# Second batch's stack loads issued by the attention blocks, and a rewritten fp4 rounding

## The chip, the cores and the metric

The kernel is one program on one core of a Trainium2 chip. TensorE (PE) multiplies, VectorE (DVE) and ScalarE (ACT) work elementwise, GpSimd (POOL) helps, and SyncE (SP) issues DMA transfers. The engines run their own instruction streams in order and meet at semaphores. The metric is the device time of one execution in microseconds (us); lower is better.

## The reference, cut to what matters

Eight residual layers on 2048 tokens of 128 features: linear attention, an fp4 network, a wide attention, a mixture of experts, a block-masked attention with 16 heads of 8, a ternary network, a causal rotary attention with 16 heads of 8, and another mixture of experts. The change touches the second, the fifth and the seventh. In the second, weights, inputs and hidden values are all rounded to a grid of eight sizes, by blocks of 16:

```python
_GRID = [0.0, 0.5, 1.0, 1.5, 2.0, 3.0, 4.0, 6.0]
_MID = [0.25, 0.75, 1.25, 1.75, 2.5, 3.5, 5.0]
scale = max(max(abs(xb)) / 6.0, 1e-12)          # of each block of 16
idx = searchsorted(_MID, abs(xb / scale))
q = _GRID[idx] * sign(xb) * scale
h = silu(fp4_linear(x, w_gate)) * fp4_linear(x, w_up); out = fp4_linear(h, w_down)
```

The two attentions compute `softmax(q k^T * scale) v` for each head, the one with masks of 64x64 blocks and a threshold on the block maxima, the other causal and with rotated q and k.

## The kernel before, in words

The layers run one behind the other. Each step of a layer is a `Block`: five instruction streams, and a barrier of all engines at its end, so the next block starts when the last engine has run out of instructions, SP included. A DMA that SP has issued need not have landed for that; only a wait makes an engine stay.

**The fp4 network** (`fp4_mlp`, profile lines 1130 to 1286) has six rounding jobs of `quantise_fp4`: the weights (1120 elements in each partition), the whole normed input (2048), and the hidden values `h` of four token groups (1408 each). One job on DVE is: the block maximum (L1104), two small steps on the 70 to 128 scales (L1106, L1108), the division (L1110, into `size`), then, after ACT has made the absolute value of `size` (L1097), comparisons with the seven midpoints: two that start the chains (L1114, L1115), five that add to them (L1120), one that joins the chains (L1123), one with the sign (L1125), and the product with the scale (L1127). All buffers are f32. PE then transposes the rounded tiles, ACT copies them out of PSUM (L1241, L1250), and PE multiplies. Between two jobs on `h` DVE makes the next group's four products `silu(gate) * up` (L1260), for which PE (L1212, L1215) and ACT (L1232) go in turns with DVE through two buffers; `add` (L1269) brings a finished group into the residual `x_res`. The order in each engine is the order of the code.

**The preparations** (`blocked_prepare` for layer five, `narrow_prepare` for layer seven) project q and k in four chunks of 512 tokens (two for each of the two batches), split each into three bf16 parts (`parts`, on DVE for q and on POOL for k), store the parts to a scratch tensor in DRAM (six DMAs for a chunk), and read them back in another layout into the stacks `q_stack` and `k_stack` (16 DMAs for a batch). SP does this in one stream: stores of chunks 0 and 1, loads of batch 0, stores of chunks 2 and 3, a wait for the stores, loads of batch 1:

```python
for k in range(2):
    for half in range(2):
        sp.wait_ge(written[k][half], 16 * runs * (b + 1))
```

**The attentions** (`blocked_attention`, `causal_attention`) go through eight groups of four heads ("quads"), four for each batch. The first matmul of quads 0, 2, 4 and 6 waits for one of four semaphores `stacked[0]` to `stacked[3]`, each of which counts eight of the loads. Both open with a stretch in which PE makes score tiles and DVE takes their maxima (L2500, L1844), before ACT's exponentials begin. `blocked_attention` keeps the values of six quarters in the buffers `ut`.

Of the kernel before, what the change touches and what calls it, by code (L numbers as in the profile page):

```python
# [7 lines left out]
F32 = mybir.dt.float32  # L8
BF16 = mybir.dt.bfloat16
# [4 lines left out]
P = 128  # L14
# [4 lines left out]
BANK = 512  # L19
# [1066 lines left out]
def quantise_fp4(dve, act, src, dst, blocks, bufs, step, signs_ready, at, n):  # L1086
# [5 lines left out]
    signs, size, big, small = views["signs"], views["size"], views["big"], views["small"]  # L1092
    if act is not None:
        act.wait_ge(step, at + 1)
        act.activation(signs, src, ACT.Sign).then_inc(signs_ready, 1)
        act.wait_ge(step, at + 4)
        act.activation(size, size, ACT.Abs).then_inc(signs_ready, 1)  # L1097
        return
# [15 lines left out]
    dve.tensor_scalar(big, size, 5.0, 2.0, ALU.is_gt, ALU.mult).then_inc(step, 1)  # L1114
    dve.tensor_scalar(small, size, 1.75, None, ALU.is_gt).then_inc(step, 1)  # L1115
    now = at + 6
    for chain, mids in ((big, (3.5, 2.5)), (small, (1.25, 0.75, 0.25))):
        for mid in mids:
            dve.wait_ge(step, now)
            dve.scalar_tensor_tensor(chain, size, mid, chain, ALU.is_gt, ALU.add).then_inc(step, 1)  # L1120
            now += 1
    dve.wait_ge(step, now)
    dve.scalar_tensor_tensor(small, big, 2.0, small, ALU.mult, ALU.add).then_inc(step, 1)  # L1123
    dve.wait_ge(step, now + 1)
    dve.scalar_tensor_tensor(small, small, 0.5, signs, ALU.mult, ALU.mult).then_inc(step, 1)  # L1125
    dve.wait_ge(step, now + 2)
# [6 lines left out]
def fp4_mlp(nc, c, w):  # L1133
# [6 lines left out]
    total = down_at + hidden  # L1140
    with ExitStack() as ctx:
# [3 lines left out]
        def sb(what, shape):  # L1145
            return c.sbuf(ctx, f"fp4_{what}", shape)

        bufs = {k: sb(k, [P, TOKENS]) for k in ("signs", "size", "big", "small")}
# [14 lines left out]
        w_in = blocked(w[:, :])  # L1163
        x_in = blocked(c.xn[:, :, :].rearrange("p t d -> p (t d)"))

        def jobs(g):

            if g == 0:
                return w_in, w_in, total // 16
            if g == 1:  # L1170
                return x_in, x_in, TOKENS // 16
            hh = h[g % 2][:, :, :].rearrange("p t f -> p (t f)")
            return blocked(hh), blocked(hh), TPC * hidden // 16

        @block.tensor
        def _(pe):
# [7 lines left out]
            pe.wait_ge(step, 2 * FP4_STEPS)  # L1184
            for t in range(TILES):
                mm = pe.transpose(c.bank(4 + t // TPC)[:, t % TPC * P:(t % TPC + 1) * P], c.xn[:, t, :], c.ident[:, :])
                if t % TPC == TPC - 1:
                    mm.then_inc(turned, 1)
            pe.wait_ge(copied, 3 + CHUNKS)

            def tail(g):

                pe.wait_ge(step, (3 + g) * FP4_STEPS)
# [14 lines left out]
            for g in range(CHUNKS):  # L1208
                for j in range(TPC):
                    t = g * TPC + j  # L1210
                    wait_from(pe, gate_act, t - 1)
                    pe.matmul(c.bank(t % 2)[:, 0:hidden], c.xt[:, t * P:(t + 1) * P], wt[:, 0, 0:hidden],  # L1212
                              start=True, stop=True).then_inc(gate_done, 1)
                    wait_from(pe, h_ready, t - 1)
                    pe.matmul(c.bank(2 + t % 2)[:, 0:hidden], c.xt[:, t * P:(t + 1) * P], wt[:, 1, 0:hidden],  # L1215
                              start=True, stop=True).then_inc(up_done, 1)
                if g:
                    tail(g - 1)
# [3 lines left out]
        def _(act):  # L1222
            def signs_of(n):
                src, dst, blocks = jobs(n)
                quantise_fp4(None, act, src, dst, blocks, bufs, step, signs, n * FP4_STEPS, n)
# [12 lines left out]
            signs_of(1)  # L1238
            for g in range(CHUNKS):
                act.wait_ge(turned, 2 + g)  # L1240
                act.copy(c.xt[:, g * BANK:(g + 1) * BANK], c.bank(4 + g)).then_inc(copied, 1)  # L1241
            gates(0)
            for g in range(CHUNKS):
                signs_of(g + 2)
# [8 lines left out]
        def _(dve):  # L1253
            def products(g):
                wait_from(dve, h_turned, tiles_h * (g - 1))
                for j in range(TPC):
                    t = g * TPC + j
                    dve.wait_ge(gate_act, t + 1)
                    dve.wait_ge(up_done, t + 1)
                    dve.tensor_tensor(h[g % 2][:, j, :], c.bank(2 + t % 2)[:, 0:hidden], gated[t % 2][:, :],  # L1260
                                      ALU.mult).then_inc(h_ready, 1)
            def quantise(n):
                src, dst, blocks = jobs(n)
                quantise_fp4(dve, None, src, dst, blocks, bufs, step, signs, n * FP4_STEPS, n)
# [1643 lines left out]
```

## Time and profile before

| | us |
|---|---|
| median of 3 runs (2299.62 to 2306.74) | 2301.79 |
| profiled execution, whole | 2307.08 |
| profiled execution, span from first to last instruction | 2305.2 |

| engine | busy us | share of the span |
|---|---|---|
| PE | 1764.3 | 77% |
| DVE | 1460.1 | 63% |
| ACT | 1054.6 | 46% |
| POOL | 162.3 | 7% |

The shares are averages over eight layers with different limits; what a change in one layer is worth has to be read in that layer's stretch. The fp4 network lies at 137 to 304 us, the preparation of layer five ends at 1079 us, that of layer seven at 1787 us.

### The profile page before, as it was taken

What the parts mean: (1) busy time and instruction counts of PE and PEld (TensorE: products, weight loads), DVE (VectorE), ACT (ScalarE), POOL (GpSimd) and SP (SyncE); (2) the same over time, 40 slices, a digit from 0 to 9 for tenths busy, and PEclk for the clock granted to TensorE, in tenths of its full rate; (3) what the DMA queues carried; (4) which work ended last, traced back from release to release, by engine and by line L of the source; (5) the groups of instructions that cost most, each with busy time, mean ns of one, the idle gap of its engine ahead of it and who ended that gap; (6) DMA issues with size and microseconds to landing.
All of it is one profiled execution on the core that took longest, in us unless ns stands there. A gap on an engine that the chain in (4) does not pass through costs nothing. (4 is left out here: it accounts for less than half of the span.)

```text
span 2305.2 us, 43260 instructions
## 1 busy us (share of the span) xinstructions
PE 1764.3 (77%) x17447; PEld 983.5 (43%) x17447; DVE 1460.1 (63%) x2776; ACT 1054.6 (46%) x1909; POOL 162.3 (7%) x143
## 2 busy tenths in 40 slices
PE   4724368998999489974588888888583688886998
PEld 2512234444444256642144444454352344434665
DVE  4477855665666567775977777760325877743666
ACT  2122225664666322232287777778320266673221
POOL 0000000111121110031000000000023000000000
PEclk8756678999999689986599999999786599996999
DMA  1000000000000000018000000000107200000001
GB/s 36 0 0 0 0 27 1 1 1 1 1 1 2 1 18 17 21 56 192 1 2 2 2 2 2 2 2 2 34 9 187 33 2 2 2 2 8 17 17 32
DMA packets 32099, 42.58 MB, mean 18 GB/s; under 512 B 3876, under 2 KB 23608, under 8 KB 31800
## 3 DMA queue, kind: packets, MB, share of 16 engines
q1 hardware_dynamic: 31928, 40.13, 7.1%
q8 instruction: 128, 2.10, 0.4%
q14 instruction: 43, 0.35, 0.1%
HBM read 26.49 MB, written 13.63 MB: 17 GB/s over the span
## 5 line engine op out<-in xcount | busy, mean ns | idle before, releaser
L2500 DVE TENSOR_REDUCE blm_tops<-psum 128x16 f32<-128x1024 f32 x256 | 306.7, 1221 | 86.8 <-PE psum L2268 83.1
L2424 ACT ACTIVATE blm_e<-psum 128x512 f32<-128x512 f32 x512 | 278.5, 596 | 44.9 <-PE psum L2299 44.3
L946 ACT ACTIVATE wide_e<-psum,wide_minus_top 128x1024 f32<-128x1024 f32 x128 | 143.5, 1121 | 135.5 <-DVE wide_minus_top L1031 135.5
L1844 DVE TENSOR_REDUCE cau_tops<-psum 128x2 f32<-128x1024 f32 (+1 forms) x192 | 175.3, 953 | 46.0 <-PE psum L1679 33.1
L1802 ACT ACTIVATE cau_e<-psum 128x512 f32<-128x512 f32 (+1 forms) x320 | 160.9, 556 | 81.1 <-PE psum L1707 47.4
L1031 DVE TENSOR_REDUCE wide_minus_top<-psum 128x1 f32<-128x1024 f32 x128 | 150.8, 1220 | 35.7 <-PE psum L848 35.7
L439 DVE SCALAR_TENSOR_TENSOR x_res<-psum,moe_comb,x_res 128x128 f32<-128x128 f32 x528 | 148.6, 344 | 38.2 <-PE psum L382 37.0
L848 PE MATMUL psum<-wide_kt,wide_qt 64*128 64x512 f32 x512 | 150.9, 667 | 24.2 <-ACT wide_e L946 13.4
L382 PEld LDWEIGHTS psum<-moe_w,moe_prod 128*128 128x128 f32 x1056 | 138.5, 191 | 62.8 <-issue 62.4
L1036 DVE COPY wide_et<-psum 128x512 f32<-128x512 f32 x128 | 88.5, 691 | 119.0 <-PE psum L866 117.4
L2294 PE MATMUL psum<-blk_q_stack,blk_k_stack 64*128 64x256 bf16 x1024 | 130.9, 278 | 37.8 <-ACT blm_e L2424 37.8
L392 PE MATMUL psum<-x_norm_t,moe_w 128*128 128x512 f32 x264 | 139.1, 609 | 9.6 <-DMA moe_w<-in_l3f_weights_dram 8.8
L2268 PE MATMUL psum<-blk_k_stack,blk_q_stack 64*128 64x512 bf16 x512 | 109.5, 425 | 44.5 <-DVE blm_tops L2500 22.4
L2309 PE MATMUL psum<-blm_e,blk_v 128*32 128x256 f32 x2048 | 139.4, 390 | 2.3 <-ACT x_norm_t L2450 1.0
L382 PE MATMUL psum<-moe_w,moe_prod 128*128 128x128 f32 x1056 | 139.3, 275 | 0.0
L394 PE MATMUL psum<-x_norm_t,moe_w 128*128 128x512 f32 x264 | 137.1, 601 | 0.0
L2299 PE MATMUL psum<-blk_mask_t,blk_hot 64*128 64x256 bf16 x1024 | 128.5, 274 | 0.0
L866 PEld LDWEIGHTS psum<-identity,wide_e 64*128 64x128 f32 x2048 | 82.0, 142 | 100.4 <-issue 99.3
L882 PE MATMUL psum<-wide_et,wide_v 128*64 128x512 f32 x512 | 123.3, 604 | 0.0
L1674 PE MATMUL psum<-rot_k_stack,rot_q_stack 64*128 64x512 bf16 (+3 forms) x384 | 72.0, 377 | 63.4 <-DVE cau_masks L1888 32.7
L414 ACT ACTIVATE moe_gated<-psum,moe_w 128x512 f32<-128x512 f32 x68 | 46.9, 690 | 137.0 <-PE psum L392 137.0
L2294 PEld LDWEIGHTS psum<-blk_q_stack,blk_k_stack 64*128 64x128 bf16 x1024 | 50.3, 94 | 131.1 <-ACT blm_e L2424 106.6
(347 smaller groups left out, 2898.7 us busy)
## 6 DMA issues: line engine op xcount, KB each, us to landing
moe_w<-in_l1f_weights_dram SPq DMA_DIRECT2D x17, 193.5 KB, 2.4
rows_blk<-prep_blk_parts SPq DMA_DIRECT2D x8, 384.0 KB, 4.4
rows_rot<-prep_rot_parts SPq DMA_DIRECT2D x8, 384.0 KB, 4.7
moe_w<-in_l3f_weights_dram SPq DMA_DIRECT2D x16, 192.0 KB, 2.3
rows_blk<-prep_blk_parts SPq DMA_DIRECT2D x8, 256.0 KB, 4.4
blk_q_stack<-rows_blk SPq DMA_DIRECT2D x8, 256.0 KB, 7.7
blk_k_stack<-rows_blk SPq DMA_DIRECT2D x8, 256.0 KB, 10.0
rows_rot<-prep_rot_parts SPq DMA_DIRECT2D x8, 256.0 KB, 4.8
```

Of the source, the lines that this page charges most:

```text
L382: mm = pe.matmul(y_ps[g % 2][:, j * P:(j + 1) * P], prod[g % 2][:, j * P:(j + 1) * P], w[k][:, 2 * P:3 * P], start=True, stop=True)
L392: pe.matmul(a_ps[g % 2], w[k][:, 0:P], x, start=True, stop=True).then_inc(a_ready, 1)
L439: op = dve.scalar_tensor_tensor(c.x[:, t, :], y_ps[g % 2][:, j * P:(j + 1) * P], comb[:, t, e:e + 1] if isinstance(e, int) else comb[:, t, ...
L848: mm = pe.matmul(score_bank(T, h, half), qt[rows, hp, t * P:(t + 1) * P], kt[rows, hp, half * BANK:(half + 1) * BANK], start=True, stop=True)
L946: act.activation(e[h][:, :, :], score_ps(T, h), ACT.Exp, bias=minus_top[:, T, h:h + 1], accum_out=l[:, T, h:h + 1]).then_inc(exp_ready, 1)
L1031: dve.tensor_reduce(minus_top[:, T, h:h + 1], score_ps(T, h), AX.XY, ALU.max, negate=True).then_inc(top_ready, 1)
L1802: act.activation(out[:, 0:width], second_ps[(unit + h) % 3][:, 0:width], ACT.Exp, scale=SCALE).then_inc(exp_done, 1)
L1844: dve.tensor_reduce(tops[:, lo // BANK, p, t, :], src[:, :, 0:hi - lo], AX.X, ALU.max).then_inc(taken, 1)
L2294: pe.matmul(second_ps[(unit + h) % 3][:, at:at + 2 * P], k_stack[rows_of(h), gp, keys], q_stack[rows_of(h), gp, q], start=True, stop=False)
L2309: mm = pe.matmul(av_ps[32 * j:32 * j + 32, h * 2 * P:(h + 1) * 2 * P], v_window(n, 2 * p + h, 4 * half + j), e[(16 * n + part) % 3][:, h, ...
L2424: act.activation(out, second_ps[(unit + h) % 3], ACT.Exp, scale=SCALE).then_inc(exp_done, 1)
L2500: dve.tensor_reduce(tops[:, 2 * p:2 * p + 2, t, lo // BLK:(lo + BANK) // BLK], src.rearrange("p h (b j) -> p h b j", j=BLK), AX.X, ALU.max ...
```

## The change

`quantise_fp4` uses another arithmetic. Sizes up to 2 lie on a grid of halves, so they are rounded by adding `even = 1.5 * 2**22`, twice with an offset so that ties go as the reference's, and taking the lesser (`low`, `high`); sizes over 2.5 are counted as before (`big`). ACT makes the absolute value of the source, not of the quotient, so its step can go ahead of the division. `signs`, `big` and `small` become bf16. There are still 14 DVE instructions in a job. The input is rounded in four jobs of 512 elements in place of one of 2048, and a group's products are made within the job before it (`between`).

In both attentions SP gets a stream of its own that issues the loads of batch 1; for layer seven also the stores of the last chunk. The preparations end after the stores of chunk 3 (layer five) and of chunk 2 (layer seven). `parts` must live on: in layer seven they are allocated around both blocks, in layer five they lie in the first two of the `ut` buffers, and ACT waits for the stores before its first exponentials.

```diff
-    dve.tensor_tensor(size, src, per_block(inv), ALU.mult).then_inc(step, 1)
+    dve.wait_ge(signs_ready, 2 * n + 1)
+    dve.tensor_tensor(size, size, per_block(inv), ALU.mult).then_inc(step, 1)
+    between(0)
+    dve.wait_ge(step, at + 4)
+    dve.tensor_scalar(low, size, even, None, ALU.add).then_inc(step, 1)
+    dve.tensor_scalar(high, size, even + 0.5, None, ALU.add).then_inc(step, 1)
+    dve.tensor_scalar(big, size, 5.0, 2.0, ALU.is_gt, ALU.mult).then_inc(step, 1)
+    between(1)
...
+    dve.scalar_tensor_tensor(big, size, 3.5, big, ALU.is_gt, ALU.add).then_inc(step, 1)
+    dve.scalar_tensor_tensor(low, high, 0.5, low, ALU.subtract, ALU.min).then_inc(step, 1)
+    between(2)
...
+    dve.scalar_tensor_tensor(big, size, 2.5, big, ALU.is_gt, ALU.add).then_inc(step, 1)
+    dve.tensor_scalar(small, low, even, 2.0, ALU.subtract, ALU.min).then_inc(step, 1)
+    between(3)
...
+    dve.tensor_tensor(small, small, big, ALU.add).then_inc(step, 1)
...
+    dve.tensor_tensor(small, small, signs, ALU.mult).then_inc(step, 1)
...
     dve.tensor_tensor(dst, small, per_block(scale), ALU.mult).then_inc(step, 1)
...
+        bufs = {k: sb(k, [P, most]) for k in ("size", "low", "high")}
+        bufs.update({k: sb(k, [P, most], BF16) for k in ("signs", "big", "small")})
...
+                if n:
+                    act.wait_ge(step, (n - 1) * FP4_STEPS + 10)
+                if n >= of_h:
+                    act.wait_ge(h_ready, TPC * (n - of_h + 1))
+                act.activation(blocked(bufs["size"][:, 0:blocks * 16]), src, ACT.Abs).then_inc(signs, 1)
+                act.wait_ge(step, n * FP4_STEPS + 1)
+                act.activation(blocked(bufs["signs"][:, 0:blocks * 16]), src, ACT.Sign).then_inc(signs, 1)
...
+def store_rows(sp, scratch, parts, written, k, g):
+    s = g % 2
+    for part, (at, count) in enumerate(PRODUCT_RUNS):
...
+        sp.dma_start(scratch[k][:, at:at + count, g * BANK:(g + 1) * BANK], src).then_inc(written[k][s], 16)
+def load_rows(sp, scratch, stacks, written, stacked, b):
+    for k in range(2):
+        for half in range(2):
+            sp.wait_ge(written[k][half], 16 * len(PRODUCT_RUNS) * (b + 1))
...
@@ causal_attention
+        @block.sync
+        def _(sp):
+            scratch, written, split = pending
+            for k in range(2):
+                sp.wait_ge(split[k], 5 * CHUNKS)
+                store_rows(sp, scratch, parts, written, k, CHUNKS - 1)
+            load_rows(sp, scratch, (q_stack, k_stack), written, stacked, 1)
@@ blocked_attention
+        @block.sync
+        def _(sp):
+            load_rows(sp, scratch, (q_stack, k_stack), written, stacked, 1)
...
+            for k in range(2):
+                for s in range(2):
+                    act.wait_ge(written[k][s], 16 * len(PRODUCT_RUNS) * BATCH)
```

DVE in the fp4 network, one job on `h` and the four products behind it, before (`fp_h`, `fp_size` and so on are the buffers named above; the number at the end is a count of like rows):

```order
L1104 TENSOR_REDUCE fp_scale<-fp_h 128x88
L1106 TENSOR_SCALAR fp_scale<-fp_scale 128x88
L1108 RECIPROCAL fp_scale<-fp_scale 128x88
L1110 TENSOR_TENSOR fp_size<-fp_h,fp_scale 128x1408
L1114 TENSOR_SCALAR fp_big<-fp_size 128x1408
L1115 TENSOR_SCALAR fp_small<-fp_size 128x1408
L1120 SCALAR_TENSOR_TENSOR fp_big<-fp_size,fp_big 128x1408 x2
L1120 SCALAR_TENSOR_TENSOR fp_small<-fp_size,fp_small 128x1408 x3
L1123 SCALAR_TENSOR_TENSOR fp_small<-fp_big,fp_small 128x1408
L1125 SCALAR_TENSOR_TENSOR fp_small<-fp_small,fp_signs 128x1408
L1127 TENSOR_TENSOR fp_h<-fp_small,fp_scale 128x1408
L1260 TENSOR_TENSOR fp_h<-psum,fp_gated 128x352 x4
```

The same place now, from the division on:

```order
L1106 TENSOR_TENSOR fp_size<-fp_size,fp_scale 128x1408
L1276 TENSOR_TENSOR fp_h<-psum,fp_gated 128x352
L1109 TENSOR_SCALAR fp_low<-fp_size 128x1408
L1110 TENSOR_SCALAR fp_high<-fp_size 128x1408
L1111 TENSOR_SCALAR fp_big<-fp_size 128x1408
L1276 TENSOR_TENSOR fp_h<-psum,fp_gated 128x352
L1114 SCALAR_TENSOR_TENSOR fp_big<-fp_size,fp_big 128x1408
L1115 SCALAR_TENSOR_TENSOR fp_low<-fp_high,fp_low 128x1408
L1276 TENSOR_TENSOR fp_h<-psum,fp_gated 128x352
L1118 SCALAR_TENSOR_TENSOR fp_big<-fp_size,fp_big 128x1408
L1119 TENSOR_SCALAR fp_small<-fp_low 128x1408
L1276 TENSOR_TENSOR fp_h<-psum,fp_gated 128x352
```

Three rows follow in the job (L1122, L1125, L1127). The products of the next group have moved in between its steps, and three SCALAR_TENSOR_TENSOR stand where there were seven.

SP at the end of the preparation of layer seven, before: the last three of the stores of chunk 3 and the first two of the 16 loads of batch 1 (`rows_rot` is the scratch tensor); the branch that ends the block comes behind the 16th load.

```order
L1508 DMA rows_rot<-prep_rot_parts 128x3x512
L1508 DMA rows_rot<-prep_rot_parts 128x2x512
L1508 DMA rows_rot<-prep_rot_parts 128x512
L1528 DMA rot_q_stack<-rows_rot 32x4x1024
L1528 DMA rot_q_stack<-rows_rot 16x4x1024
```

The same queue now, from the last three of the stores of chunk 2:

```order
L1340 DMA rows_rot<-rot_parts 128x3x512
L1340 DMA rows_rot<-rot_parts 128x2x512
L1340 DMA rows_rot<-rot_parts 128x512
L1370 UNCONDITIONAL_BRANCH
L1675 UNCONDITIONAL_BRANCH
L1340 DMA rows_rot<-rot_parts 128x3x512
L1340 DMA rows_rot<-rot_parts 128x2x512
L1340 DMA rows_rot<-rot_parts 128x512
```

The end of the block (the branches) has moved ahead of six stores and 16 loads.

SP at the same point of layer five, before, the last stores of chunk 3 and the first loads of batch 1:

```order
L2091 DMA rows_blk<-prep_blk_parts 128x3x512
L2091 DMA rows_blk<-prep_blk_parts 128x2x512
L2091 DMA rows_blk<-prep_blk_parts 128x512
L2104 DMA blk_q_stack<-rows_blk 32x4x1024
L2104 DMA blk_q_stack<-rows_blk 16x4x1024
```

And now:

```order
L1340 DMA rows_blk<-blk_ut 128x3x512
L1340 DMA rows_blk<-blk_ut 128x2x512
L1340 DMA rows_blk<-blk_ut 128x512
L1950 UNCONDITIONAL_BRANCH
L2260 UNCONDITIONAL_BRANCH
L1355 DMA blk_q_stack<-rows_blk 32x4x1024
L1355 DMA blk_q_stack<-rows_blk 16x4x1024
```

Here the end of the block has moved ahead of the 16 loads alone.

## Rows read from the trace of the kernel before

**Rows 1.** DVE's groups in the fp4 network by shape: busy us, mean ns | idle before.

```profile
L1120 DVE SCALAR_TENSOR_TENSOR fp_small<-fp_size,fp_small 128x1408 f32<-128x1408 f32 x12 | 19.5, 1626 | 0.4
L1260 DVE TENSOR_TENSOR fp_h<-psum,fp_gated 128x352 f32<-128x352 f32 x16 | 8.1, 522 | 19.3 <-PE psum L1215 19.3
L1097 ACT ACTIVATE fp_size<-fp_size 128x1408 f32<-128x1408 f32 x4 | 5.5, 1378 | 4.4 <-DVE fp_size L1110 4.4
L1114 DVE TENSOR_SCALAR fp_big<-fp_size 128x1408 f32<-128x1408 f32 x4 | 3.6, 894 | 5.8 <-ACT fp_size L1097 5.8
```

**Rows 2.** Busy us by engine: fp4 network, then two stretches of layer five's opening maxima.

```profile
core 0: us, PE busy (x) PEld busy (x) DVE busy (x) ACT busy (x) POOL busy (x), PEclk, DMA share, GB/s
137.00:308.00 171.00, 54.39 (x233) 39.82 (x233) 131.35 (x131) 37.08 (x50) 0.00 (x0) 0.63 0.01 4
...
1085.00:1090.00 5.00, 2.44 (x10) 0.42 (x8) 5.00 (x6) 0.00 (x0) 0.00 (x0) 0.50 1.08 170
1090.00:1095.00 5.00, 2.84 (x10) 0.52 (x10) 5.00 (x6) 0.00 (x0) 0.00 (x0) 0.50 0.10 13
```

**Rows 3.** DVE in time order, job edges: start, length, instruction [idle before].

```profile
183.86 2.29 DVE L1127 TENSOR_TENSOR x_norm<-fp_small,fp_scale 128x2048 f32<-128x2048 f32 x1
...
198.31 1.62 DVE L1104 TENSOR_REDUCE fp_scale<-fp_h 128x88 f32<-128x1408 f32 x1
...
276.42 1.61 DVE L1104 TENSOR_REDUCE fp_scale<-fp_h 128x88 f32<-128x1408 f32 x1
...
295.46 1.63 DVE L1127 TENSOR_TENSOR fp_h<-fp_small,fp_scale 128x1408 f32<-128x1408 f32 x1
```

**Rows 4.** PE and ACT in time order around the transposes of the fp4 network.

```profile
187.36 0.59 ACT L1241 COPY x_norm_t<-psum 128x512 f32<-128x512 f32 x1 [22.21 <-PE psum L1186]
190.56 1.54 PE L1212 MATMUL psum<-fp_wt,x_norm_t 128*128 128x352 f32 x2 [0.68 <-ACT x_norm_t L1241]
...
229.84 0.75 PE L1215 MATMUL psum<-fp_wt,x_norm_t 128*128 128x352 f32 x2
...
300.00 0.58 ACT L1250 COPY fp_ht<-psum 96x512 f32<-96x512 f32 x1 [0.27 <-PE psum L1197]
300.72 2.92 PE L1204 MATMUL psum<-fp_down,fp_ht 128*128 128x128 f32 x24 [0.76 <-ACT fp_ht L1250]
```

**Rows 5.** Time order in layer five, then groups of layer seven: bf16 on DVE.

```profile
1042.49 0.43 DVE L734 CAST prep_blk_parts<-prep_blk_full 128x512 bf16<-128x512 f32 x1 [0.69 <-ACT prep_blk_full L2007]
...
L1854 DVE COPY rot_q_stack<-psum 3x2048 bf16<-3x2048 bf16 x8 | 9.7, 1217 | 6.0 <-PE psum L1688 6.0
```

**Rows 6.** Layer five, end of the preparation, in time order; last, L2104's landing times.

```profile
1061.67 2.94 ACT L1999 CAST blk_mask_q<-psum 128x128 bf16<-128x128 f32 x16 [4.92 <-PE psum L1961]
...
1052.32 13.23 SPq L2091 DMA_DIRECT2D rows_blk<-prep_blk_parts  x12
1071.16 1.75 SPq L2104 DMA_DIRECT2D blk_q_stack<-rows_blk  x4
...
1079.25 0.91 DVE L2603 MEMSET blm_top<- 128x1024 uint32 x1 [18.01 <-PEq L1921]
...
DMA to landing us min/median/max: 3.8/9.2/13.9
```

**Rows 7.** Layer seven, end of the preparation, in time order; last, L1528's landing times.

```profile
1751.59 1.84 SPq L1528 DMA_DIRECT2D rot_k_stack<-rows_rot  x4
...
1757.25 15.18 SPq L1508 DMA_DIRECT2D rows_rot<-prep_rot_parts  x12
...
1759.23 6.07 SPq L1508 DMA_DIRECT2D rows_rot<-prep_rot_parts  x2
...
1778.17 1.93 SPq L1528 DMA_DIRECT2D rot_q_stack<-rows_rot  x4
...
1784.23 1.84 SPq L1528 DMA_DIRECT2D rot_k_stack<-rows_rot  x4
1786.76 0.91 DVE L1886 MEMSET cau_top<- 128x1024 uint32 x1 [22.49 <-PEq L1322]
...
DMA to landing us min/median/max: 3.9/8.6/14.1
```

More of the change, by code:

```diff
@@ L1083, in _, with quantise_fp4 @@
             dve.scalar_tensor_tensor(c.x[:, :, :], y[:, :, :], 2 ** -0.5, c.x[:, :, :], ALU.mult, ALU.add)
-def quantise_fp4(dve, act, src, dst, blocks, bufs, step, signs_ready, at, n):
+def quantise_fp4(dve, src, dst, blocks, bufs, step, signs_ready, at, n, between):
+    even = 1.5 * 2.0 ** 22
     views = {k: b[:, 0:blocks * 16].rearrange("p (b k) -> p b k", k=16) for k, b in bufs.items() if k != "scale"}
     scale, inv = bufs["scale"][:, 0, 0:blocks], bufs["scale"][:, 1, 0:blocks]
[L1092 to L1098, printed above, removed]
+    signs, size, low, high, big, small = (views[k] for k in ("signs", "size", "low", "high", "big", "small"))
     every = [P, blocks, 16]
@@ L1161, in blocked, with job @@
             return ap.rearrange("p (b k) -> p b k", k=16)
[L1163 to L1173, printed above, removed]
+        def job(n):
+            if n == 0:
+                flat = w[:, 0:total]
+            elif n < of_h:
+                flat = c.xn[:, (n - of_x) * TPC:(n - of_x + 1) * TPC, :].rearrange("p t d -> p (t d)")
+            else:
+                flat = h[(n - of_h) % 2][:, :, :].rearrange("p t f -> p (t f)")
+            return blocked(flat), flat.shape[1] // 16
         @block.tensor
@@ L1183, in _, with turn_x, products @@
             mm.then_inc(turned, 1)
[L1184 to L1189, printed above, removed]
+            def turn_x(g):
+                pe.wait_ge(step, (of_x + g + 1) * FP4_STEPS)
+                for j in range(TPC):
+                    mm = pe.transpose(c.bank(4 + g)[:, j * P:(j + 1) * P], c.xn[:, g * TPC + j, :], c.ident[:, :])
+                mm.then_inc(turned, 1)
+            def products(g):
+                pe.wait_ge(copied, 4 + g)
+                for j in range(TPC):
+                    t = g * TPC + j
+                    wait_from(pe, gate_act, t - 1)
+                    pe.matmul(c.bank(t % 2)[:, 0:hidden], c.xt[:, t * P:(t + 1) * P], wt[:, 0, 0:hidden],
+                              start=True, stop=True).then_inc(gate_done, 1)
+                    wait_from(pe, h_ready, t - 1)
+                    pe.matmul(c.bank(2 + t % 2)[:, 0:hidden], c.xt[:, t * P:(t + 1) * P], wt[:, 1, 0:hidden],
+                              start=True, stop=True).then_inc(up_done, 1)
             def tail(g):
-                pe.wait_ge(step, (3 + g) * FP4_STEPS)
+                pe.wait_ge(step, (of_h + g + 1) * FP4_STEPS)
                 wait_from(pe, ht_ready, tiles_h * g)
@@ L1208, in _ @@
             for g in range(CHUNKS):
[L1209 to L1216, printed above, removed]
+                turn_x(g)
+            for g in range(CHUNKS):
+                products(g)
                 if g:
@@ L1253, in _, with product, quantise @@
         def _(dve):
[L1254 to L1264, printed above, removed]
+            def product(g, j):
+                t = g * TPC + j
+                if j == 0:
+                    wait_from(dve, h_turned, tiles_h * (g - 1))
+                dve.wait_ge(gate_act, t + 1)
+                dve.wait_ge(up_done, t + 1)
+                dve.tensor_tensor(h[g % 2][:, j, :], c.bank(2 + t % 2)[:, 0:hidden], gated[t % 2][:, :],
+                                  ALU.mult).then_inc(h_ready, 1)
+            def quantise(n, between=lambda k: None):
+                src, blocks = job(n)
+                quantise_fp4(dve, src, src, blocks, bufs, step, signs, n * FP4_STEPS, n, between)
             def add(g):
@@ L2743, in stage_l2_attn @@
         mask_q = c.sbuf(ctx, "blk_mask_q", [P, QUADS, 4, TPB, NBLK], BF16)
+        ut = [c.sbuf(ctx, f"blk_ut{k}", [P, 4, 2, 2 * P]) for k in range(6)]
         with ExitStack() as prep:
```

158 lines of the change are left out of this document (64 added, 94 removed).

## The prediction

> **What bounds the kernel now.** I read the busy time by stretches first, because the shares of the whole span mix eight layers. In the fp4 network, 137 to 308 us, DVE is busy for 131 of 171 us while PE has 54 and ACT 37 [rows 2]: DVE is the bound there, and what it does not fill it waits. The groups of that stretch say for what: each comparison on 1408 elements takes 1.63 us, the four jobs on `h` wait 5.8 us for ACT's absolute value, and the products wait 19.3 us for PE [rows 1]. Then I looked in time order at the ends of the two preparations, where every engine is idle. In layer five DVE stands still for 18.0 us until the attention begins at 1079.25 [rows 6], in layer seven for 22.5 us until 1786.76 [rows 7]. In both the last thing to run is SP's issuing of the second batch's loads; the block ends 0.69 us after it (1784.23 + 1.84 = 1786.07 against 1786.76 [rows 7]). So three stretches are bound by what the change touches, and each is worth its own length, since the blocks follow one another.
>
> **Layer five, the moved loads.** SP's 12 stores end at 1052.32 + 13.23 = 1065.55 [rows 6]; the block now ends there. Late next is ACT with its mask copies, 1061.67 + 2.94 = 1064.61 [rows 6], 0.9 us earlier, so SP still sets the end. The attention starts at 1065.55 + 0.69 = 1066.24 in place of 1079.25: **13.0 us**. Its first matmul waits for loads of batch 0. These were all issued before 1052.32, and none took longer than 13.9 us to land [rows 6], so the worst is 1066.2, no wait. SP's wait for the stores now stands in the attention's own stream, and nothing is queued behind it but these loads, first needed four quads later. ACT's new wait (stores landed, 1071.16, when SP went on [rows 6]) stands ahead of its first exponentials, which come only after a quad of 32 maxima and 14 of the next; six at most fit into 5 us [rows 2], so some 40 us cover it, and without that cover it would cost 5.
>
> **Layer seven, the moved stores and loads.** Twelve stores are issued from 1757.25 to 1772.43; the fifth and sixth, the last of chunk 2, end at 1759.23 + 6.07 = 1765.30 [rows 7]. There the block now ends; DVE is done at 1786.76 - 22.49 = 1764.27 [rows 7], covered by 1 us. Start 1765.30 + 0.69 = 1765.99 in place of 1786.76: **20.8 us**. The first matmul waits for the first half of the loads, issued by 1751.59 + 1.84 = 1753.43; the longest landing, 14.1 us [rows 7], makes that 1767.5 at worst, and the median 8.6 makes it 1762. Bounds 0 to 2 us lost; I take 0, since the longest belongs rather to the later half that is queued behind.
>
> **The fp4 jobs on `h`.** Removed in each: seven SCALAR_TENSOR_TENSOR at 1.63 and two TENSOR_SCALAR at 0.89, 13.2 us [rows 1]. Put in: three and four of these, 8.5 us, and two TENSOR_TENSOR whose operands are all bf16. The trace has no such row. The bounds are 0.89 (like TENSOR_SCALAR, the full rate) and 1.63 (like the f32 steps with two sources, half of it). Nearest is a copy of 2048 bf16 elements that takes 1.22 us even out of PSUM [rows 5], thus at the full rate, for 1.22 is less than the 1.63 of 1408 elements at half rate; I take 0.89. Writing bf16 from f32 doesn't slow a one-source step: 512 elements in 0.43 [rows 5]. Saved 13.2 - 8.5 - 1.8 = 2.9 a job, 11.8 for four (5.8 at the other bound).
>
> The Trainium skill has the same step in "VectorE: DVE Perf Modes", section "The perf-mode tier table": tensor_tensor on bf16 in SBUF runs at two elements a cycle, on fp32 at one (1224 and 2293 ns for 2048 elements). The trace agrees with the second (the rounded input's 2.29 us [rows 3]); no run here yet shows the first, and by it the sum would stay at my 2242.5, without it 2251.7.
>
> *Waits.* The old 5.8 us for the absolute value go. The new one: ACT's order puts the next Abs behind three copies of the transposed `h`. In the last group these end at 300.58 [rows 4], 3.5 us after the job's end at 297.09 [rows 3]; with Abs's 1.38 [rows 1] that is 4.9 us. DVE arrives after maximum and scale steps, about 2.8 us (the job's 20.7 us less the 13.2, two products at 1.63 and the wait of 1.45 make 2.8), or 3.4 with an `add`. Waits: none in the first job, 2.1, 1.5 and 1.5 in the others; net gain 0.7. The products: of 19.3 us of waiting [rows 1] some 10.1 lie ahead of the first job (198.31 - 186.15 less four products of 0.52 [rows 1, 3]); the other 9.2 go, since between the steps PE and ACT have time. In their place DVE waits at the first product of jobs two and three: PE is held by the transposes and the down product until 303.64 - 297.09 = 6.55 us after the job before [rows 3, 4], and needs two pairs (0.75 each, overlapped [rows 4]), 7.8 us; DVE is there at 4.9 + 1.6 = 6.5. Twice 1.3 us; net gain 6.6. Sum for `h`: 11.8 + 0.7 + 6.6 = **19.1 us** of 98.8 (198.31 to 297.09).
>
> **The jobs on weights and input.** From 1.626 at 1408 and 2.293 at 2048 [rows 1, 3] an instruction costs 0.16 us plus 1.04 ns an element, or half of that at the full rate. Weights: four steps of 1.33 less four of 0.74, and the wait scaled to 1.15: **3.5 us**. Input: four of 2.29 less four of 1.22, and a wait of 2.1: 6.4; but in four jobs each of 14 instructions starts three times more, 42 x 0.16 = 6.7: **0.3 us lost**. In return PE has only four tiles left to transpose when the last job ends. Before, it began the gate products at 190.56, 4.4 us after the rounded input's end at 186.15, because it waited for all four copies [rows 3, 4]. The first four tiles were through at 187.36, 1.2 us after; from there it can go on now, as the first copy was long since made. What follows on DVE hangs on PE's start: **3.2 us**. (At the slow bound weights lose 1.2 and input 2.1 us.)
>
> **Sum.** 19.1 + 3.5 - 0.3 + 3.2 = 25.5 for fp4; with 13.0 and 20.8 it is 59.3 us. The profiled execution took 2307.08 (span 2305.2), so 2247.8; it was 5.3 us above the median of the runs, 2301.79, for which the forecast is **2242.5**.
>
> **Rivals.** (1) *bf16 products at half rate.* The bf16 two-source step is unseen; the f32 ones all run so [rows 1, 3]. Against it stands the bf16 copy [rows 5]. It costs 5.9 + 2.1 + 1.2 = 9.2 us: 2251.7. (2) *The block's end waits for the transfers,* so that the change doesn't do what it says: the attention would start only when the stores have landed, 1071.16 and 1778.17 [rows 6, 7]. Gains 7.4 and 7.9 in place of 33.8, with fp4 2261. Against it: SP left the loads before they can have landed, and the next block began 0.69 us later all the same [rows 7]. (3) *Slower than before: the openings of both attentions crawl beside the transfers.* They now run while the DMA engines are full, until about 1090 and 1798, some 56 us in all. To eat 59 us and the 7 that count, they would have to go at under half their pace. Against it: at 1085 to 1090, with the DMA share at its full 1.08, DVE was busy for 5.00 of 5 us, as at 1090 to 1095 with 0.10 [rows 2]. Time then 2309 or more.
>
> **How the numbers follow.** Forecast 0.76, its own range 2234 to 2249 (2 us for the landing, 4 for the waits of `h`, the spread of the runs); rival 1 0.13; rival 2 0.05; rival 3 0.02; more hidden than I count 0.04. The range 2233 to 2255 holds the first two and leaves out most of the rest. About 0.3%, 7 us, is what a measurement here can tell from no change: faster 0.97, same 0.01, slower 0.02.
>
> **What would show it.** Right: DVE's first step of the attentions 0.7 us behind SP's last store in the preparation, idle before it some 5 and 1.7 us; the fp4 network shorter by 25 us, its two bf16 steps near 0.9 us, a wait of about 2 us ahead of the division in the later jobs. Wrong: these steps at 1.63; a first matmul of layer seven held by the loads; gaps between the maxima of layer five while the loads run; exponentials that wait for the stores.

## The result and the profile after

The kernel after takes 2239.34 us (median of 4 runs, 2235.77 to 2241.97), the kernel before beside it 2303.45 (4 runs, 2299.62 to 2306.74): a ratio of 0.9726 with a 95% interval of 0.9702 to 0.9751, 64 us less. The forecast was 2242.5, in a range of 2233 to 2255, and faster. The profiled execution has a span of 2235.8 us against 2305.2.

Where the time went is read by cutting both traces at the same marks: the first block maximum of the fp4 network, its last `add`, the first POOL instruction of each preparation, and DVE's first instruction of each attention.

| us | before | after | change | forecast |
|---|---|---|---|---|
| layer one (to the start of fp4) | 137.46 | 131.81 | -5.7 | 0 |
| fp4 network | 166.91 | 144.34 | -22.6 | -25.5 |
| layers three and four | 713.11 | 706.77 | -6.3 | 0 |
| layer five, preparation to attention | 61.77 | 49.25 | -12.5 | -13.0 |
| to the preparation of layer seven | 640.21 | 640.75 | +0.5 | 0 |
| layer seven, preparation to attention | 67.30 | 43.99 | -23.3 | -20.8 |
| the rest, to the span's end | 518.44 | 518.89 | +0.5 | 0 |

The stretches that the change touches gave 58.4 us, where 59.3 were forecast. The other 11 of the 69.4 us between these two traces lie where no line was changed.

**The two preparations.** Rows of the kernel after (start, length, instruction, idle before it): the end of layer five's preparation, then that of layer seven's, with the openings of both attentions.

```profile
1025.94 2.93 ACT L2029 CAST blk_mask_q<-psum 128x128 bf16<-128x128 f32 x16 [4.92 <-PE psum L1991]
1016.67 14.81 SPq L1340 DMA_DIRECT2D rows_blk<-blk_ut  x12
1032.17 0.91 DVE L2625 MEMSET blm_top<- 128x1024 uint32 x1 [6.66 <-PEq L1950]
1037.11 1.74 SPq L1355 DMA_DIRECT2D blk_q_stack<-rows_blk  x4
1077.39 1.91 ACT L2449 COPY blk_q_stack<-psum 3x1024 bf16<-3x1024 bf16 x2 [48.52 <-PE psum L2296]
...
1708.57 15.60 SPq L1340 DMA_DIRECT2D rows_rot<-rot_parts  x12
...
1708.57 7.64 SPq L1340 DMA_DIRECT2D rows_rot<-rot_parts  x6
1716.91 0.91 DVE L1915 MEMSET cau_top<- 128x1024 uint32 x1 [1.33 <-PEq L1370]
1718.99 1.04 DVE L1873 TENSOR_REDUCE cau_tops<-psum 128x2 f32<-128x256 f32 x2 [0.68 <-PE psum L1708]
1724.15 6.61 DVE L1873 TENSOR_REDUCE cau_tops<-psum 128x2 f32<-128x1024 f32 x7 [0.38 <-PE psum L1703]
1730.01 1.74 SPq L1355 DMA_DIRECT2D rot_q_stack<-rows_rot  x4
```

In layer five SP's stores end at 1016.67 + 14.81 = 1031.48, and DVE begins 0.69 us later: the step of [rows 6] with the loads taken out. DVE's idle time is 6.66 instead of 18.01. In layer seven the sixth store's issue ends at 1708.57 + 7.64 = 1716.21, and DVE begins 0.7 us later, at 1716.91; its idle time is 1.33 instead of 22.49 [rows 7]. Of the other six stores one had begun, and all 16 loads come later. The first maxima wait 0.68 us for PE, as they did in the kernel before (at 1788.83), so no load is late. ACT's first work in layer five's attention comes at 1077.39 and waited for PE; the stores had landed by 1037.11, when SP went on.

Busy time by engine in the first 15 us of layer five's attention, first after, then before (length, then PE, PEld, DVE, ACT, POOL; granted clock, DMA share, GB/s):

```profile
1032.17:1047.00 14.83, 7.72 (x26) 1.28 (x26) 14.12 (x13) 0.00 (x0) 0.00 (x0) 0.50 0.93 216
```

```profile
1079.25:1094.00 14.75, 7.65 (x26) 1.28 (x26) 14.04 (x13) 0.00 (x0) 0.00 (x0) 0.50 0.82 128
```

The same 13 DVE instructions take the same time, as between full and empty DMA in [rows 2]: the opening does not crawl beside the transfers. Layer seven's does not either: its first 38 DVE instructions are busy for 27.41 us of 32.09 at a DMA share of 0.96, before for 27.56 of 32.24 at 0.36.

**The fp4 network.** DVE's groups in the four jobs on `h` of the kernel after, which answer to [rows 1] (184.11 to 266.53 us; busy us, mean ns, idle before):

```profile
L1106 DVE TENSOR_TENSOR fp_size<-fp_size,fp_scale 128x1408 f32<-128x1408 f32 x4 | 6.5, 1626 | 5.7 <-ACT fp_size L1236 5.7
L1114 DVE SCALAR_TENSOR_TENSOR fp_big<-fp_size,fp_big 128x1408 bf16<-128x1408 f32 x4 | 6.5, 1617 | 0.0
L1276 DVE TENSOR_TENSOR fp_h<-psum,fp_gated 128x352 f32<-128x352 f32 x12 | 6.2, 519 | 8.0 <-PE psum L1200 8.0
L1125 DVE TENSOR_TENSOR fp_small<-fp_small,fp_signs 128x1408 bf16<-128x1408 bf16 x4 | 3.6, 892 | 0.1
L1119 DVE TENSOR_SCALAR fp_small<-fp_low 128x1408 bf16<-128x1408 f32 x4 | 3.5, 885 | 0.0
L1122 DVE TENSOR_TENSOR fp_small<-fp_small,fp_big 128x1408 bf16<-128x1408 bf16 x4 | 3.5, 884 | 0.0
```

The two products with all operands in bf16 take 0.88 and 0.89 us, the value chosen, while a step with f32 sources stays at 1.62 though it writes bf16 (L1114). The wait for the absolute value is 5.7 us in all (5.1 forecast). What is off is the 8.0 us ahead of the `h` products, where 2.6 were forecast. PE in time order shows why (the transposes of the first group, then the down product of all four):

```profile
201.35 2.82 PE L1209 MATMUL psum<-identity,fp_h 128*128 128x128 f32 x12 [8.80 <-DVE fp_h L1127]
204.84 5.49 PE L1216 MATMUL psum<-fp_down,fp_ht 128*128 128x128 f32 x24 [0.67 <-ACT fp_ht L1266]
228.31 5.46 PE L1216 MATMUL psum<-fp_down,fp_ht 128*128 128x128 f32 x24 [0.76 <-ACT fp_ht L1266]
251.97 2.92 PE L1216 MATMUL psum<-fp_down,fp_ht 128*128 128x128 f32 x24 [0.76 <-ACT fp_ht L1266]
270.18 5.25 PE L1216 MATMUL psum<-fp_down,fp_ht 128*128 128x128 f32 x24 [0.76 <-ACT fp_ht L1266]
```

The down product takes 2.92 us in [rows 4], and so it stands in the sum. Here three of four take 5.25 to 5.49: the granted clock while they run is 0.50 to 0.54, the lower level (1.2 instead of 2.4 GHz), and 1.00 in the one of 2.92. In the kernel before it was 2.91 to 2.94 in all four. There the first three groups' transposes (L1197) came straight behind PE's products, and only the last came out of idle time:

```profile
275.07 2.29 PE L1197 MATMUL psum<-identity,fp_h 128*128 128x128 f32 x12
278.17 2.92 PE L1204 MATMUL psum<-fp_down,fp_ht 128*128 128x128 f32 x24 [0.81 <-ACT fp_ht L1250]
297.14 2.82 PE L1197 MATMUL psum<-identity,fp_h 128*128 128x128 f32 x12 [16.05 <-DVE fp_h L1127]
```

The change moved these products into the job, and so it put 8.8 us of idle time ahead of the transposes (11.7 in the last group). DVE's first products behind the first two wait 3.86 and 4.15 us, and the end behind the last job is 9.62 us instead of 7.28.

### The profile page after: what moved, and what is told of

The parts are those of the page before. It is cut to its first block and busy times, and to the rows that moved or that the text cites. A ratio compares the mean times of both kernels' runs of the same rounds, so it can differ in the third digit from the quotient of the medians.

```text
span 2235.8 us, 43335 instructions
## 1 busy us (share of the span) xinstructions
PE 1753.9 (78%) x17447; PEld 980.3 (44%) x17447; DVE 1444.8 (65%) x2818; ACT 1053.2 (47%) x1915; POOL 162.3 (7%) x143
## 5 line engine op out<-in xcount | busy, mean ns | idle before, releaser
L848 PE MATMUL psum<-wide_kt,wide_qt 64*128 64x512 f32 x512 | 146.8, 650 | 23.3 <-ACT wide_e L946 12.7
```

The costliest lines, as they stand in the source:

```text
L848: mm = pe.matmul(score_bank(T, h, half), qt[rows, hp, t * P:(t + 1) * P], kt[rows, hp, half * BANK:(half + 1) * BANK], start=True, stop=True)
```

## The experiments

Three questions: do the two halves of the change add up to their terms; is the bf16 term the rate of the bf16 products; and where do the time lost by the down products and the 11 us in unchanged code come from?

**e1, the new fp4 network alone.** The kernel before with two functions of the kernel after:

```diff
-def quantise_fp4(dve, act, src, dst, blocks, bufs, step, signs_ready, at, n):
+def quantise_fp4(dve, src, dst, blocks, bufs, step, signs_ready, at, n, between):
...
-    dve.tensor_tensor(size, src, per_block(inv), ALU.mult).then_inc(step, 1)
+    dve.tensor_tensor(size, size, per_block(inv), ALU.mult).then_inc(step, 1)
+    between(0)
...
```

> The kernel before with the new fp4 network alone. Theory A (the touched stretches carry the gain, the rest of the profile's difference is the granted clock falling differently from run to run): the fp4 network 22 to 23 us shorter, as in the profile after (166.9 to 144.3); the whole 22 to 26 us shorter; the idle stretches at the ends of the preparations unchanged at 18 and 22 us. Theory B (a shorter fp4 network also brings layer three a higher clock): the whole about 29 us shorter, 6 of them in layer three (304.4 to the start of layer five's preparation: 713 before, 707 after).

Measured: 2270.49 us against 2301.81, ratio 0.9858 (0.9835 to 0.9881): 31.3 us gained. The network itself is 144.31 us long, as in the kernel after, so 22.6 of this are its own. Layers three and four take 706.71, 6.4 less than in the kernel before, as theory B said; the whole gained more than either theory.

**e2, the moves alone.** The kernel after with the old `quantise_fp4` and `fp4_mlp`:

```diff
-def quantise_fp4(dve, src, dst, blocks, bufs, step, signs_ready, at, n, between):
+def quantise_fp4(dve, act, src, dst, blocks, bufs, step, signs_ready, at, n):
...
```

> The kernel after with the old fp4 network: the moved transfers alone. Theory A: layer five's attention 12 to 13 us and layer seven's 20 to 21 us sooner behind the start of their preparation (61.8 and 67.3 us before), the whole 32 to 36 us shorter, fp4 at 167 us, layer three as before within the spread of the runs. Theory B: the same, and layer three at 713 us. Rival 2 of the prediction (the block's end waits for transfers): 15 us.

Measured: 2269.43 us, ratio 0.985 (0.9827 to 0.9873): 32.4 gained, forecast 33.8. The preparation of layer five takes 49.41 to its attention, that of layer seven 46.80; fp4 takes 166.93, layers three and four 711.18, 2 us less than before, so theory A's "as before within the spread" holds.

**e3, the kernel after again,** no edit.

> The kernel after once more, for the spread. Theory A: 59 to 66 us shorter than before; the lengths of the stretches that the change does not touch (up to the fp4 network 131.8 us in the first profile, layers three and four 706.8) come out otherwise by several us, with another granted clock. Theory B: layers three and four stay at 707 within 1 us.

Measured: 2236.47 us, ratio 0.9713 (0.9691 to 0.9735), 65.3 gained; the halves add up to 63.7. Layer one took 134.84 us in the profile, 3 more than in the first; layers three and four 706.81, as theory B said. This second profile of the same program settled more than was hoped. Its PE and DVE rows in the fp4 network:

```profile
205.80 2.82 PE L1209 MATMUL psum<-identity,fp_h 128*128 128x128 f32 x12 [8.79 <-DVE fp_h L1127]
209.30 2.94 PE L1216 MATMUL psum<-fp_down,fp_ht 128*128 128x128 f32 x24 [0.67 <-ACT fp_ht L1266]
230.22 2.92 PE L1216 MATMUL psum<-fp_down,fp_ht 128*128 128x128 f32 x24 [0.76 <-ACT fp_ht L1266]
251.12 5.46 PE L1216 MATMUL psum<-fp_down,fp_ht 128*128 128x128 f32 x24 [0.76 <-ACT fp_ht L1266]
...
213.57 0.53 DVE L1276 TENSOR_TENSOR fp_h<-psum,fp_gated 128x352 f32<-128x352 f32 x1 [1.32 <-PE psum L1200]
234.46 0.53 DVE L1276 TENSOR_TENSOR fp_h<-psum,fp_gated 128x352 f32<-128x352 f32 x1 [1.38 <-PE psum L1200]
```

Behind a down product at the high clock the first products wait 1.32 and 1.38 us, the "twice 1.3" of the prediction, and the network is 140.42 us long, 26.5 less than before. PE's idle time ahead of the first three groups' transposes is the same 8.8 us in both profiles, so its length does not decide the level: it differs between two executions of one program.

**e4, the bf16 tiles in f32.**

```diff
-        bufs.update({k: sb(k, [P, most], BF16) for k in ("signs", "big", "small")})
+        bufs.update({k: sb(k, [P, most]) for k in ("signs", "big", "small")})
```

> The kernel after with signs, big and small in f32 in place of bf16: same instructions, same order. If the two joining steps (L1122, L1125) run at double rate because all operands are 16 bit, they now take 1.63 in place of 0.89 us at 1408 elements, the weights' and input's jobs are 3.3 us longer, and those on h 1.5 us each, 6 us or somewhat less, since a longer job also gives PE more time for the products: 8 to 9 us slower than the kernel after. If the type is not the reason: no difference.

DVE's groups in the four jobs on `h` (192.41 to 279.78 us):

```profile
L1125 DVE TENSOR_TENSOR fp_small<-fp_small,fp_signs 128x1408 f32<-128x1408 f32 x4 | 6.5, 1625 | 0.1
L1122 DVE TENSOR_TENSOR fp_small<-fp_small,fp_big 128x1408 f32<-128x1408 f32 x4 | 6.5, 1622 | 0.0
L1119 DVE TENSOR_SCALAR fp_small<-fp_low 128x1408 f32<-128x1408 f32 x4 | 3.6, 890 | 0.0
```

The products go back to 1.62 us, the one-source steps stay. DVE's busy time in the jobs on `h` grows from 67.88 to 73.75 us, by 5.9; weights cost 1.2 and input 2.1: together the 9.2 of the prediction's first rival. That fp4 as a whole, 153.57 us, is also 9.2 longer than in the first profile of the kernel after is partly chance; against the second it is 13.2, and all four down products ran slow here (4.69 to 5.36). The time is 2254.5 (four runs, 2242.69 to 2259.09; ratio 0.9778, 0.9743 to 0.9813), 15 to 18 more than the kernel after; in the profiles the rest of that is layers three and four (710.07) and layer one (135.66), where nothing was changed.

**e5 and e10, the products behind the jobs.**

```diff
-                    quantise(of_h + g, lambda k: product(g + 1, k))
+                    quantise(of_h + g)
+                    for j in range(TPC):
+                        product(g + 1, j)
```

> The kernel after, with the four products of the next group put behind a job on h again, not between its steps. My theory: that interleaving is worth 6.6 us by itself, if PE's down product runs at the high clock; where it runs at the low one (5.46 us instead of 2.92, as in the first profile of the kernel after), it gives back some 5.4 us at the first product. So the fp4 network should come to 147 us here, against 144.3 and 140.4 in the two profiles of the kernel after, with three waits of some 3 us at the products behind each job and none at the first of 3.9 or 4.1; the time about 2241 to 2244. Rival: ACT's later order (Abs behind the gates) already gave the 6.6 back; then the network is as long as in the kernel after, 140 to 144, and the time 2237.

> The kernel with the products behind the jobs once more, for another profile: its six runs lay in two groups, 2230 to 2235 and four at 2245.5 to 2246, and the one profiled was the fastest. Theory: the groups differ in the granted clock of layer one (start of the fp4 network at 131.7 us in the fast one; 137 in the others) and in the speed of the down products; a profile of the slower group then shows a start of 135 to 138 us, and a fp4 network of 144 to 150. Rival: they differ behind layer five, where nothing was looked at; then these two stay as in the first profile, 131.7 and 141.6.

Measured: 2245.5 us (six runs, 2230.01 to 2245.98), ratio 0.9754 (0.9739 to 0.9769). The two profiles, spans 2228.2 and 2241.4, have fp4 lengths of 141.60 and 143.92: not the 147 of the theory, but within the 140 to 144 of its rival, though the time is neither's. The four jobs with what lies between take 80.33 and 80.70. In the kernel after it was 82.42 with two slow down products, 77.11 with none that matters. So putting the products between the steps is worth 3.2 to 3.6 us at the high clock, not 6.6, and costs about 2 where the down products run slow. Behind the jobs they wait for PE as before (1.27 and about 1.8 us in each, 9.2 and 9.5 in all), but the wait for the absolute value is then 0.6 to 0.7 instead of 5.7: the two waits cover each other. The prediction's sum has both, 6.6 less at the products and 5.1 for the absolute value; it was the expectation of e5 that took the 6.6 for the worth of the interleaving alone. PE's transposes again follow its products directly in the first three groups, and these down products take 2.91 to 2.94; the last, behind 11.7 us of idle time, takes 4.61 and 5.13. The two profiles differ by 13.2 us, of which 3.4 lie in layer one, 2.3 in fp4, 2.4 in layers three and four, and the rest behind. So the start differs as the theory said (135 to 138), fp4 just misses its 144 to 150, and over a third of the difference lies behind layer four, where nothing explains it.

**e6, PE busy ahead of the transposes.** 16 transposes of the identity are added, whose result nobody uses:

```diff
+                pe.wait_ge(step, (of_h + g) * FP4_STEPS + 11)
+                for k in range(16):
+                    pe.transpose(c.bank(4)[:, 0:P], c.ident[:, :], c.ident[:, :])
                 pe.wait_ge(step, (of_h + g + 1) * FP4_STEPS)
```

> The kernel after, with 16 transposes of the identity added on PE (result unused, 0.235 us each by the 12 transposes' 2.82) in the 4 us before the real transposes of each job, where PE otherwise idles for 8.8 us. My theory: the down product runs at 5.25 to 5.49 us in place of 2.92 because the granted clock is low when PE comes out of that idle time. Then all four take 2.92 here, the first products of jobs two and three wait 1.3 us instead of 3.9 and 4.1, and the end behind the last job is 7.3 instead of 9.6: fp4 137 to 139 us, the time 2230 to 2234. Rival: the level then is a matter of the longer history and not of these 4 us (the second profile of the kernel after had 2.94, 2.92, 5.46 and 5.21 with the same idle time); then some of the four still take 5.4 and fp4 stays at 140 to 145, the time 2237 to 2239. Layers three and four, 706.8 us in each profile with the new fp4 network and 711 to 713 with the old, should stay at 706.8 if it is PE's being busy at the end of the network that lets layer three begin at the higher clock.

PE's rows, all four groups of the down product and one of the transposes:

```profile
207.92 1.54 PE L1212 MATMUL psum<-identity,fp_h 128*128 128x128 f32 x12
210.22 2.94 PE L1219 MATMUL psum<-fp_down,fp_ht 128*128 128x128 f32 x24 [0.77 <-ACT fp_ht L1269]
230.41 2.92 PE L1219 MATMUL psum<-fp_down,fp_ht 128*128 128x128 f32 x24 [0.91 <-ACT fp_ht L1269]
250.62 2.92 PE L1219 MATMUL psum<-fp_down,fp_ht 128*128 128x128 f32 x24 [0.81 <-ACT fp_ht L1269]
268.02 2.92 PE L1219 MATMUL psum<-fp_down,fp_ht 128*128 128x128 f32 x24 [0.91 <-ACT fp_ht L1269]
```

All four take 2.92 to 2.94, and the transposes, all eight of which took 2.82 in the two profiles of the kernel after, 1.54 to 2.09; the granted clock from the first group's transposes to the end of its down product is 1.00. fp4 is 134.68 us long, better than the 137 to 139 expected, as the faster transposes also shorten the wait for the absolute value from 5.7 to 3.1. So it is the low clock that made the down products slow, and PE's work just before takes it away. But the time is 2235.0 (ratio 0.9719, 0.9693 to 0.9745), no measurable gain over the kernel after: in this profile the network began at 136.99, and layers three and four took 708.92, not 706.8.

**e7, the absolute value ahead of the copies.** ACT makes the next job's absolute value before it copies the transposed `h`; the four product slots each come some steps later in the job.

```diff
-                signs_of(of_h + g)
+                signs_of(of_h + g, True)
                 if g + 1 < CHUNKS:
                     gates(g + 1)
+                    sizes_of(of_h + g + 1)
...
```

> The kernel after, with ACT's absolute value of the next job put ahead of its three copies of the transposed h, and DVE's four product slots each a few steps later in the job so that ACT and PE have time. My theory: the waits of 2.2, 1.8 and 1.8 us ahead of the division in jobs two to four are the price of those copies standing ahead, as predicted; they go, and the first products wait less, being later: fp4 131 us (jobs two and three 17.9 us instead of 20.9 to 23.7), the time 2225. Rival: PE's down product starts 1.4 us later behind the later copies, the products of the next group wait for it all the same, and what the division gains the product loses: fp4 137 to 143, the time 2232 to 2238.

Measured: 2226.54 us, ratio 0.9671 (0.9656 to 0.9685), 10 to 13 less than the kernel after. All of the jobs on `h` in one row:

```profile
189.11:257.74 68.63, 38.82 (x154) 27.85 (x152) 67.70 (x71) 21.33 (x29) 0.00 (x0) 0.73 0.00 0
```

DVE is busy for 67.70 of 68.63 us; both waits are gone, though two of the down products still ran at 4.63 and 5.46. fp4 is 129.71 us long, 131 were expected.

**e8, all three.** e7, e6, and the stores of chunk 3 in layer five issued by the attention as in layer seven:

```diff
-            for g in range(CHUNKS):
+            for g in range(CHUNKS - 1):
...
+            for k in range(2):
+                sp.wait_ge(split[k], 5 * CHUNKS)
+                store_rows(sp, scratch, parts, written, k, CHUNKS - 1)
```

> The kernel after with three edits: Abs ahead of the copies with later product slots, the 16 extra transposes on PE ahead of the real ones, and the last stores of layer five's preparation (chunk 3) issued by the attention too. From the kernel after: 13 us for the first, 2 to 5 for the second, 2.6 for the third (the block then ends with ACT's mask copies at 1028.87 rather than with SP's stores at 1031.48): 2217 to 2221. Rival: the second edit's transposes delay the real ones and layer three no longer starts at the higher clock (its 5 to 6 us are lost); then 2224 to 2228.

Measured: 2220.66 us (five runs, 2216.34 to 2225.11), ratio 0.9649 (0.9633 to 0.9664), as expected and the best of all kernels here, 16 to 19 us below the kernel after. fp4 takes 127.84 and all four down products 2.92 to 2.94; the preparation of layer five takes 47.70, 1.6 less than the kernel after, where 2.6 were expected. Its end:

```profile
1012.98 2.93 ACT L2039 CAST blk_mask_q<-psum 128x128 bf16<-128x128 f32 x16 [4.93 <-PE psum L2001]
1016.46 0.91 DVE L2638 MEMSET blm_top<- 128x1024 uint32 x1 [3.91 <-PEq L1960]
```

Now ACT's mask copies end last (1015.91), as the prediction named them next in line, and the block ends 0.55 us behind.

**e9, the kernel before with PE busy at the end.** The 16 transposes of e6 in the old network, ahead of the last group alone:

```diff
+                if g == CHUNKS - 1:
+                    pe.wait_ge(step, (2 + g) * FP4_STEPS + 11)
+                    for k in range(16):
+                        pe.transpose(c.bank(4)[:, 0:P], c.ident[:, :], c.ident[:, :])
                 pe.wait_ge(step, (3 + g) * FP4_STEPS)
```

> The kernel before, with the same 16 extra transposes on PE, in the idle time ahead of the last group's transposes alone, so that only the last 10 us of the fp4 network and what follows can change. Open is why layers three and four, in which no line was changed, are 6 us shorter in every profile with the new network (706.4 to 706.8 us where only the moves or nothing else differ, 713.1 and 711.2 with the old one). Theory: the granted clock at layer three's opening hangs on what PE did at the end of the network, and the 6 us come with its pattern, not with any work saved; then with these transposes layers three and four should leave 711 to 713, to 705 to 710 (or come out longer), with the opening's granted clock away from 0.60, and the fp4 network itself is 0 to 2 us shorter; the time 2294 to 2302. Rival: the 6 us come with something in the new network's code or memory use; then layers three and four stay at 711 to 713 and the granted clock at 0.60 in their first 15 us, the time 2300 to 2303.

Busy time of layer three's first 15 us, of the kernel before, of the kernel after, of e9 and of e5 (the number before the last two is the granted clock):

```profile
304.37:319.37 15.00, 8.29 (x21) 4.74 (x22) 8.60 (x56) 5.87 (x12) 0.00 (x0) 0.60 0.32 101
```

```profile
276.15:291.15 15.00, 8.06 (x26) 4.80 (x27) 9.43 (x56) 6.42 (x13) 0.00 (x0) 0.77 0.30 101
```

```profile
315.44:330.44 15.00, 8.29 (x26) 4.87 (x27) 9.41 (x56) 6.42 (x13) 0.00 (x0) 0.77 0.32 101
```

```profile
273.27:288.27 15.00, 8.29 (x21) 4.73 (x22) 8.61 (x56) 5.85 (x12) 0.00 (x0) 0.55 0.31 101
```

With the old network and 16 useless transposes the opening has the clock of the kernel after, 0.77, and layers three and four take 704.02 us, less than with the new network (706.4 to 710.1 in its profiles). So the gain there is no work saved: the old network can have it too. But the first 15 us do not decide it: e5, e6 and e8 opened at 0.54 to 0.56, lower than the kernel before, and took 706.42 to 708.9, and in e6 PE was kept at work at the network's end. Over the first 100 us the granted clock was 0.85 in the two profiles with the old network as it was (711 to 713 us), 0.88 to 0.91 in those with the new one (706 to 710) and 0.93 in e9. So the gain goes with PE's clock over that longer stretch; what sets that clock is not shown, and e9 is one profile. Nor do the 16 transposes bring the high clock each time: in e9, with 1.3 us between them and the real ones, the real ones still took 2.82 us, as in the kernel before. The time does not show it: 2303.32 against 2299.1, ratio 1.0012 (0.9997 to 1.0028). The profiled execution was the longest of its ten (2311.2), since its network began at 148.88 us, 11 us later than before, after a layer one with the same code, whose granted clock from 100 us on was 0.50; what layers three and four took in the other nine isn't known.

## Why the prediction was right, point by point

**What bounds the kernel** was read rightly in all three stretches: they gave 58.4 us in the first profile and 59.8 in e3's, for the 59.3.

**Layer five** (13.0): 12.5 in the first pair of profiles, 12 to 13 in the others. SP ends the block, then ACT; the first matmul and the exponentials wait for nothing new. **Layer seven** (20.8): the idle time fell by 21.2. The other 2 us of the 23.3 are the preparation's own instructions, with unchanged code; e2 with 46.80 and e3 with 46.08 show less of them.

**The bf16 rate** was the open choice between 0.89 and 1.63; it is 0.88, and e4 shows that it hangs on the tiles' type. The Trainium skill ("VectorE: DVE Perf Modes", section "The perf-mode tier table") has tensor_tensor on bf16 at two elements a cycle and on fp32 at one; the trace now agrees with both, 0.88 and 1.62 us for 1408 elements.

**The jobs on `h`** (19.1) hold the term that was mis-sized. They gave 16.4 us in the first profile and 21.7 in the second. By parts: DVE's busy time fell from 82.17 to 67.88, 14.3 us instead of 11.8. The instructions' own durations fall by 12.0 (83.3 to 71.4); the rest is overlap, since in these traces independent steps start up to 0.09 us before the one ahead ends, and the interleaved products are such steps. The wait for the absolute value gained 0.1 and not 0.7. The waits of the products gained 1.3 in the first profile (9.3 to 8.0) and 6.6 in the second (to 2.7), where 6.6 was forecast. The step that failed is the fixed price of 2.92 us for the down product: all four had it in the trace before, the last even after 16.05 us without work on PE, and so it was taken as the only one. It has a second, 4.6 to 5.5 us at the lower clock, and the change brought it in with the idle time that it put ahead of the transposes. In all twelve profiles there are 24 down products with PE idle for only 0 to 1.4 us ahead of their transposes, and all took 2.91 to 2.94; of the 24 behind 2.5 to 16 us of idle time 8 took that, and 16 took 4.6 to 5.5. The last one of the trace before was among the 8, and that misled the prediction. Which of the two a group pays behind idle time differed between the two profiles of the kernel after (e1 repeats the first), and what decides it there stays open. e6 and e8, which keep PE at work just ahead, had the lesser price throughout. The greater price also lengthened the end behind the last job by 2.3 us. And 6.6 is not what the interleaving alone brings; e5 and e7 show that it is tied to the wait for the absolute value.

**Weights, input, x to h** (3.5, -0.3, 3.2): 3.9, 0.0 and 4.7 (3.3 in e3).

**The unchanged stretches** were taken as zero. They are not: layers three and four gave 1 to 7 us with each of the new networks, along with a higher granted clock over their first 100 us (e9); layer one takes 131 to 137 us (149 once) from one profile to the next. What sets either clock was not settled. The total, 64 for 59, was within the range; the unchanged stretches fell on the good side by 11 us in the profile, and that was luck.

**The rivals.** The first (bf16 at half rate) is excluded by the rows and by e4; the second by SP's stores ending 0.69 us ahead of the attention, before they had landed at 1037.11, and by e2; the third by the openings of both attentions, which run as fast as before.

## What to carry to other kernels

When a block ends with a barrier, read what each engine does last; transfers that the next block needs late can be issued by the next block, and the time comes back one for one until the next engine in line ends the block. When DVE is the bound, look at the waits that remain after each saving: here 12 us of instructions were saved by arithmetic and bf16 tiles, and another 8 to 14 by the order of two ACT steps and of the product slots (e7), until DVE was busy for 99% of the stretch. A short matmul group behind idle time can run at either level of PE's clock, so price it at both, whatever the trace before shows; and when a change moves work on PE, look at what it leaves idle ahead of the next group.

## What the runs showed of the hardware

PE's level can differ between two executions of one program. In layer one the loop of the linear attention goes at either level. Busy time from 50 to 80 us, the kernel before and the kernel after:

```profile
50.00:80.00 30.00, 27.86 (x96) 21.33 (x95) 10.16 (x42) 1.60 (x6) 0.00 (x0) 0.50 0.00 1
```

```profile
50.00:80.00 30.00, 23.17 (x112) 15.65 (x112) 12.09 (x50) 4.09 (x10) 0.00 (x0) 0.89 0.00 1
```

With the clock at 0.50 PE is busy for 93% of these 30 us and still isn't granted more; e3, the same program as the kernel after, went through these 30 us at 0.50 and began the fp4 network 3 us later. A difference below some 10 us in this kernel therefore has to be read from the stretch that was changed, not from the total: e6 gained 5.7 to 9.7 us of fp4 network, and nothing measurable in its median.
